# RWKV groups 3 to 7: products with v, the last sum and the denominators' inverses made by GpSimd

## The diff under test

In groups 3 to 7 GpSimd multiplies `add` and `put` by `v` (into two new tiles, `add_v` and `put_v`), raises the finished denominators to the power of minus one in place of VectorE's reciprocal, and makes the last sum `prod + h` of the rows out. In groups 0 to 2 VectorE does these as before, writing the products into the new tiles. The factor 0.5 of the last sum is put into `ffn_Wv` by one multiplication in turn 0, in all groups. The first GpSimd work of a group needs the exponentials and `v` of that group and the end of the ratio of the group before; the power needs `den_made`, and VectorE's last multiplication waits for `den_turned`.

```diff
--- before.py
+++ after.py
@@ -1805,6 +1805,11 @@
         a_st, b_st, num, den = tb("a_st", BPG * W1T), tb("b_st", BPG * W1T), tb("num", GW), tb("den", GW)
         kk = [tb(f"kk{i}", GW) for i in range(CH_RWKV)]
         gate, prod = tb("gate", GW), tb("prod", GW)
+        add_v, put_v = tb("add_v", GW), tb("put_v", GW)
+        HELPED = 3
+        minus_one = tb("minus_one", 1)
+        added_v, put_by_v, halved, den_made, den_turned, minus_made = map(
+            sem, ("added_v", "put_by_v", "halved", "den_made", "den_turned", "minus_made"))
         ps_t = [bank(f"t{i}") for i in range(2)]
         ps_kvr = [bank(f"kvr{i}") for i in range(2)]
         ps_f = [bank(f"f{i}") for i in range(2)]
@@ -1935,29 +1940,42 @@
                     co.wait()
                     co.mark(nc.vector.tensor_tensor(b3(den[:, :]), b3(keep_), b3(b_st[:, :], W1T)[:, :, 0:T], ALU.mult))
                     yield
-                    co.mark(nc.vector.tensor_tensor(add, add, v, ALU.mult))
-                    yield
+                    if g < HELPED:
+                        co.mark(nc.vector.tensor_tensor(add_v[:, :], add, v, ALU.mult))
+                        yield
                     co.wait()
-                    co.mark(nc.vector.tensor_tensor(den[:, :], den[:, :], put, ALU.add))
+                    ins = nc.vector.tensor_tensor(den[:, :], den[:, :], put, ALU.add)
+                    if g < HELPED:
+                        co.mark(ins)
+                    else:
+                        ins.then_inc(den_made, 1)
                     yield
                     for i in range(BPG):
                         cols = slice(i * T, (i + 1) * T)
+                        if g >= HELPED:
+                            dve.wait_ge(added_v, FROM + g - HELPED + 1)
                         co.mark(nc.vector.tensor_tensor_scan(a_st[:, i * W1T + 1:(i + 1) * W1T], carry[:, cols],
-                                                             add[:, cols], 0.0, ALU.mult, ALU.add))
+                                                             add_v[:, cols], 0.0, ALU.mult, ALU.add))
                         yield
                     co.wait()
                     co.mark(nc.vector.tensor_tensor(b3(num[:, :]), b3(keep_), b3(a_st[:, :], W1T)[:, :, 0:T], ALU.mult))
                     yield
-                    co.mark(nc.vector.tensor_tensor(put, put, v, ALU.mult))
+                    if g < HELPED:
+                        co.mark(nc.vector.tensor_tensor(put_v[:, :], put, v, ALU.mult))
+                        yield
+                    else:
+                        dve.wait_ge(put_by_v, FROM + g - HELPED + 1)
+                    co.wait()
+                    co.mark(nc.vector.tensor_tensor(num[:, :], num[:, :], put_v[:, :], ALU.add))
                     yield
-                    co.wait()
-                    co.mark(nc.vector.tensor_tensor(num[:, :], num[:, :], put, ALU.add))
-                    yield
 
                 def output_ratio(g):
-                    co.mark(nc.vector.reciprocal(den[:, :], den[:, :]))
+                    if g < HELPED:
+                        co.mark(nc.vector.reciprocal(den[:, :], den[:, :]))
                     co.wait()
                     co.link(nc.vector.scalar_tensor_tensor(num[:, :], kvr["r"][g % 2][:, :], 1.0, num[:, :], ALU.add, ALU.mult))
+                    if g >= HELPED:
+                        dve.wait_ge(den_turned, FROM + g - HELPED + 1)
                     nc.vector.scalar_tensor_tensor(wkv[g % 2][:, :], num[:, :], 0.5, den[:, :], ALU.mult,
                                                    ALU.mult).then_inc(wkv_ready, 1)
 
@@ -1982,10 +2000,13 @@
                                                    ALU.mult).then_inc(prod_ready, 1)
 
                 def rows_out(g):
-                    dve.wait_ge(prod_ready, FROM + g + 1)
-                    nc.vector.scalar_tensor_tensor(group(y_tok, g), prod[:, :], 0.5, group(h_tok, g), ALU.mult,
-                                                   ALU.add).then_inc(y_out, 1)
-                    yield
+                    if g < HELPED:
+                        dve.wait_ge(prod_ready, FROM + g + 1)
+                        nc.vector.tensor_tensor(group(y_tok, g), prod[:, :], group(h_tok, g), ALU.add).then_inc(y_out, 1)
+                        yield
+                    else:
+                        for _ in range(8):
+                            yield
                     dve.wait_ge(y_out, FROM + g + 1)
                     for t in range(TPG):
                         o = (g * TPG + t) * 6
@@ -2087,6 +2108,10 @@
                              front_x(0) if n == GROUPS + 1 else iter(()), front_added(2, 3) if n == GROUPS + 1 else iter(()))
                     if n == GROUPS + 1:
                         together(front_x(1))
+                    if n == 0:
+                        dve.wait_ge(loaded, FROM + 32)
+                        nc.vector.tensor_scalar(mats["ffn_Wv"][:, :], mats["ffn_Wv"][:, :], 0.5, None,
+                                                ALU.mult).then_inc(halved, 1)
                     if n < GPP:
                         gathered_in(n)
                 dve.wait_ge(stats_done, FROM + TILES)
@@ -2229,6 +2254,29 @@
                             bounds_check=ROWS0 - 1).then_inc(gathered[t % GB], 16)
                 env["renew_semaphores"](pool)
 
+                def times_v(g):
+                    _, put, add, _ = (ex[g % 2][:, i * GW:(i + 1) * GW] for i in range(KINDS))
+                    pool.wait_ge(exped, FROM + g + 1)
+                    pool.wait_ge(kvr_sb, FROM + 3 * g + 3)
+                    pool.wait_ge(wkv_ready, FROM + g)
+                    nc.gpsimd.tensor_tensor(add_v[:, :], add, kvr["v"][g % 2][:, :], ALU.mult).then_inc(added_v, 1)
+                    nc.gpsimd.tensor_tensor(put_v[:, :], put, kvr["v"][g % 2][:, :], ALU.mult).then_inc(put_by_v, 1)
+                    pool.wait_ge(den_made, FROM + g - HELPED + 1)
+                    nc.gpsimd.tensor_tensor(den[:, :], den[:, :], minus_one[:, :].broadcast_to([P, GW]),
+                                            ALU.pow).then_inc(den_turned, 1)
+
+                def rows_added(g):
+                    pool.wait_ge(prod_ready, FROM + g + 1)
+                    nc.gpsimd.tensor_tensor(group(y_tok, g), prod[:, :], group(h_tok, g), ALU.add).then_inc(y_out, 1)
+
+                nc.gpsimd.memset(minus_one[:, :], -1.0).then_inc(minus_made, 1)
+                pool.wait_ge(minus_made, FROM + 1)
+                for n in range(HELPED + 1, GROUPS + 3):
+                    if n - 1 < GROUPS:
+                        times_v(n - 1)
+                    if n - 3 >= HELPED:
+                        rows_added(n - 3)
+
             @block.tensor
             def _(pe):
                 def turn(src, g, ready, bank_, read, done):
@@ -2291,6 +2339,7 @@
                         turn(y_tok, n + 1, rows1, ps_t[0], xa_ready, fm1_ps)
                     if n == 2:
                         pe.wait_ge(loaded, FROM + 32)
+                        pe.wait_ge(halved, FROM + 1)
                     if 0 <= n - 2 < GROUPS:
                         feed_in(n - 2, range(0, 3))
                     if 0 <= n - 1 < GROUPS:
```

## The program it belongs to

```python
def _wkv(time_decay, time_first, k, v):
    ...
    def step(carry, kv_t):
        aa, bb, pp = carry
        kk, vv = kv_t
        ww = time_first + kk
        p = jnp.maximum(pp, ww)
        e1 = jnp.exp(pp - p)
        e2 = jnp.exp(ww - p)
        out = (e1 * aa + e2 * vv) / (e1 * bb + e2)
        ww2 = pp + w
        p2 = jnp.maximum(ww2, kk)
        e1b = jnp.exp(ww2 - p2)
        e2b = jnp.exp(kk - p2)
        return ((e1b * aa + e2b * vv, e1b * bb + e2b, p2), out)
...
rwkv = jax.nn.sigmoid(r) * _wkv(time_decay, time_first, k, v)
x = x + jnp.einsum('bto,co->btc', rwkv, att_Wo)
...
kk = jnp.square(jax.nn.relu(jnp.einsum('btc,hc->bth', xk2, ffn_Wk)))
kv = jnp.einsum('bth,ch->btc', kk, ffn_Wv)
rkv = jax.nn.sigmoid(jnp.einsum('btc,oc->bto', xr2, ffn_Wr)) * kv
return x + rkv
```

## Baseline

| what | value |
|---|---|
| time, median of 3 (lowest, highest) | 1238.99 us (1238.88, 1240.56) |
| the profiled execution's own time, its span | 1243.84 us, 1242.0 us |
| VectorE busy | 783.4 us (63%) |
| TensorE matmul busy | 894.0 us (72%) |
| ScalarE busy | 629.8 us (51%) |
| GpSimd busy | 513.1 us (41%) |

### Its profile

One profiled execution on the slowest core, in us unless ns is written; L12 is line 12 of the kernel. 1 busy time (PEld: TensorE's weight loads), 2 busy tenths in 40 slices (PEclk: granted clock), 3 DMA queues, 4 the chain that ended last, 5 costly groups with the idle time before them and its releaser, 6 DMA issues. The chain is left out here.

```text
span 1242.0 us, 19811 instructions
## 1 busy us (share of the span) xinstructions
PE 894.0 (72%) x5650; PEld 689.5 (56%) x5652; DVE 783.4 (63%) x2423; ACT 629.8 (51%) x1304; POOL 513.1 (41%) x634
## 2 busy tenths in 40 slices
PE   3896766664439999939874566677668999999910
PEld 2633555553328889929863233444456977777710
DVE  5489589897765657304767599998867411006436
ACT  4355677774733234414332566776765645555500
POOL 0003555554146666644773775000005662036055
PEclk9998577776559999969997768879777999999965
DMA  7950000001501136436643111000031132223032
GB/s 210 289 157 1 1 0 0 0 0 37 204 28 44 47 121 194 141 116 178 162 126 98 48 45 35 1 0 1 1 130 52 54 112 81 60 75 96 27 92 61
DMA packets 133844, 97.00 MB, mean 78 GB/s; under 512 B 11648, under 2 KB 125696, under 8 KB 132736
## 3 DMA queue, kind: packets, MB, share of 16 engines
q1 hardware_dynamic: 121472, 70.79, 19.1%
q0 software_dynamic: 12288, 25.19, 7.2%
HBM read 45.61 MB, written 50.33 MB: 77 GB/s over the span
## 5 line engine op out<-in xcount | busy, mean ns | idle before, releaser
L1110 POOL DMA_INDIRECT e_xs<-h_tok,rows_of x128 | 128.5, 1004 | 104.4 <-DVEq L1571 37.1
L739 ACT ACTIVATE mask<-ps_q,k_neg 128x256 bf16<-128x256 f32 x256 | 101.0, 489 | 34.9 <-PE ps_q L853 34.9
L1123 POOL DMA_INDIRECT e_got<-e_ys,e_rows_of x64 | 65.6, 1026 | 127.0 <-DMA e_ys<-e_y_rows 108.1
L1259 PE MATMUL e_ps_gu<-e_w_all,e_x_turned 128*128 x384 | 97.1, 398 | 14.4 <-DVE e_hidden L1729 13.8
L1738 DVE COPY e_y_rows<-e_ps_y 128x512 f32<-128x512 f32 x20 | 13.8, 692 | 138.0 <-PE e_ps_y L1307 138.0
L853 PE MATMUL ps_q<-q_parts,pick 128*128 (+1 forms) x256 | 56.6, 360 | 51.9 <-DVE mask L651 46.3
L1442 ACT ACTIVATE e_hidden<-e_ps_up 128x512 f32<-128x512 f32 x80 | 47.8, 598 | 84.2 <-PE e_ps_up L1289 84.2
L1259 PEld LDWEIGHTS e_ps_gu<-e_w_all,e_x_turned 128*128 128x128 f32 x384 | 72.9, 200 | 25.0 <-issue 16.1
L2226 POOL DMA_INDIRECT c_got<-e_ys,rows_of x64 | 71.2, 1113 | 36.1 <-issue 19.2
L1110 POOL DMA_INDIRECT e_xs<-h_tok,e_rows_of x64 | 65.7, 1026 | 49.4 <-issue 17.1
L1437 ACT ACTIVATE e_hidden<-e_ps_gu 128x512 f32<-128x512 f32 x48 | 28.7, 599 | 111.9 <-PE e_ps_gu L1259 111.9
(11 more groups left out here) (402 smaller groups left out, 2513.6 us busy)
## 6 DMA issues: line engine op xcount, KB each, us to landing
e_x_rows<-e_xs SPq DMA_DIRECT2D x68, 256.0 KB, 2.9
e_ys<-e_y_rows SPq DMA_DIRECT2D x68, 256.0 KB, 2.3
e_xs<-zeros SPq DMA_DIRECT2D x2, 6144.0 KB, 34.2
e_w_all<-in_w SPq DMA_DIRECT2D x4, 1536.0 KB, 12.9
e_xs<-zeros SPq DMA_DIRECT2D x2, 2560.0 KB, 27.4
e_w_all<-in_w SPq DMA_DIRECT2D x4, 1024.0 KB, 11.0
x_tok<-in_x SPq DMA_DIRECT2D x4, 512.0 KB, 6.1
e_xs<-h_tok,rows_of POOLq DMA_INDIRECT x128, 2.2
```

What stands on the lines that cost most here:

```text
L739: last = nc.scalar.activation(mask[u][QS // 2 + j][keys][:, h * T:(h + 1) * T], psq[1][:, h * T:(h + 1) * T], ACT.Sign, bias=k_neg[u][:, k ...
L1110: nc.gpsimd.indirect_dma_start(out=xs[part], out_offset=bass.IndirectOffsetOnAxis(ap=rows_of[:, t * K + k:t * K + k + 1], axis=0), in_=til ...
L1123: nc.gpsimd.indirect_dma_start(out=got[t % GB][:, k * P:(k + 1) * P], out_offset=None, in_=ys[part], in_offset=bass.IndirectOffsetOnAxis(a ...
L1259: last = nc.tensor.matmul(ps_gu[n % 2][:, t * 2 * P:(t + 1) * 2 * P], x_turned[n % 2][:, t * P:(t + 1) * P], at(w_all, col, 2 * P), start= ...
```

## A guess before measuring

It took a loop through VectorE, TensorE and ScalarE, with the ratio on it, to bound the RWKV turns; wkv 2.0 us earlier in five turns saves 10 us, less about 1 us of costs: 1229 us, between 1216 and 1250.

## On the chip

Run time went up by 30.5%.

The changed kernel takes 1617.98 us (median of 9 runs, 1616.62 to 1624.5) beside 1240.85 us before (10 runs, 1238.88 to 1245.41). The ratio is 1.3047, 95% interval 1.3022 to 1.3071: 377 us slower. The forecast was 1229 us, between 1216 and 1250.

A forecast was written before the change was run, and what follows sets the result against it.

The forecast's parts named there:

- The price of the power: GpSimd's inverse of the denominators, priced by no row: guessed at 8 us, costing nothing to about 5, breaking even at about 10.
- strongest danger: A power of 14 us: wkv 4 us later in each of five turns, end at about 1259 us; slower given 0.26.
- The chain that makes the wait: From exponentials to wkv: 2.6 us, the power, 0.7 us; with 8 us wkv comes 2.0 us earlier in each turn.
- What a quick inverse is worth: TensorE's wait for wkv, 2.7 us a turn, counts; a power of 5 us would save 4 a turn, 20 in all.
- The products and the last sum: Moving two products spares VectorE about 1.3 us a turn before wkv; the last sum falls into slack.
- halving the weights: Putting the factor 0.5 into the weights, with a slower last sum at the tail, costs about 1 us.

## Review

### Why the prediction was wrong

The main cause: GpSimd's power of minus one takes 82.3 us for a 128x512 tile, and it lies on the path in each of five turns. VectorE stood still 379.0 us before `wkv` until a power ended, and TensorE 365.2 us before the attention's projection until that `wkv` came. With only the power moved to GpSimd the kernel took 1608.84 us, 367 of the 377 us; with the reciprocal alone put back on VectorE it took 1251.89 us.

**The price of the power: wrong, and the step that failed.** The forecast had no row for the power, took 8 us as a guess, and named 14 us as its strongest danger. It measured 82.3 us, ten times the guess. A multiplication of the same operands in the same place takes 1.36 us, so it is the operation. It goes by the column, 0.159 us each: 128 of the 512 columns took 21.04 us, and the kernel with the power of these alone 1314.18 us. VectorE's reciprocal of the whole tile takes 3.35 us. A guess chosen in the middle of the values at which the sum comes out well had no ground in the profile, and the range of 1216 to 1250 us put on it was far too narrow: it held the unknown term to about 12 us.

**The chain that makes the wait: right in kind, too short at both ends.** The forecast had `wkv` follow the exponentials by 2.6 us, the power and 0.7 us, free below 5 us and even at about 10. With 82.3 us in it, that chain gives 85.6 us where a turn took 13.3, and 5 x 72.3 = 362 us: the mechanism holds, and the price alone accounts for nearly all of the loss. In the changed kernel the power started 3.1 to 5.2 us after the start of the denominators' scans, largely as GpSimd's products slowed down VectorE's instructions beside them, and `wkv` itself took 1.7 us instead of 0.7 in three turns, beside GpSimd's last sum. With the power alone on GpSimd neither is there: from the end of the denominators' sum to the start of `wkv` 9.2 us passed in one turn before (9.2 to 10.8 in the others), 5 x (82.3 - 9.2) = 366 us (363 with each turn's own number), and that kernel cost 367.

**What a quick inverse is worth: wrong.** The forecast read from a total of 18.8 us in seven waits of TensorE's weight loads for `wkv` that 2.7 us a turn were on the path, and that with a power of 5 us some 20 us would be won. That total ranges over the whole kernel: in the stretch of the five changed turns the loads waited 5.5 us and the matmuls 1.2 us, and 9.9 us of the matmuls' 12.1 us are one wait in the turn of the first group. With the reciprocal simply left out of the five turns, the kernel before took 1238.27 us beside 1240.85, about 4 us less by the ratio (0.9969), for 16.7 us of VectorE's time. VectorE is busy 90 us of 100 in this stretch (786 to 886 us), and still most of what it is spared turns into waiting: its waits for TensorE's projection grew from 3.5 to 15.1 us, as TensorE is at feed-forward chunks when `wkv` comes, and those for ScalarE's exponentials from 5.1 to 6.4.

**The products and the last sum: wrong in sign.** The forecast counted 1.3 us a turn for the products and found the last sum in slack. With the products alone on GpSimd the kernel took 1245.5 us beside 1240.85 (ratio 1.0032); with the last sum there too 1251.89 beside 1241.61. VectorE is spared two products of 0.68 us a turn, but what it does beside them takes 1.8 to 2.1 us longer: its two scans 2.30 us instead of 1.27 and the multiplication behind them 1.50 instead of 0.69, or, in the turn of group 3, sixteen weighted sums 6.31 instead of 4.29. Over five turns that is 9.6 us lost for 6.8 us spared. The last sum slows a mix (a blend that VectorE makes for the feed-forward layer) from 0.75 to 1.78 us, and where it is on GpSimd the next block starts 4.1 us later, besides its own 0.6. The forecast allowed about 1 us for it and for halving the weights.

**TensorE's clock: a small part at most.** The granted clock was 0.60 over 785 to 1300 us after, between the levels of 1.2 and 2.4 GHz, against 0.85 over 786 to 886 us before; TensorE waited for `wkv` some 73 us in every turn before it went on. Past the block nothing of it is lost: from the start of the next block to the end the kernel before took 323.3 us and the changed one 320.9. Within the block, with the power alone moved, the power's length less the time that passed there before gives 363 to 366 us for five turns, and 367 were measured, without a term for the clock.

### What to carry to other kernels

An operation that no row prices is not to be guessed inside the range in which the change pays: look for the bound at which it loses, ask what speaks for its being below, and widen the range if nothing does. Before a saving is counted, look at who waits for the result in exactly the turns that change, at the matmuls and not the weight loads alone: here 16.7 us of the stretch's busiest engine were worth about 4. Elementwise work moved from VectorE to GpSimd is not free even where GpSimd is idle, if it runs beside VectorE's instructions with two inputs in SBUF: here two products that spared VectorE 1.36 us a turn cost it 1.8 to 2.1. It is also worth asking what still runs on GpSimd at the end of a block: here a last sum left there went with 4.1 us more of idle time.

### What the runs showed of the hardware

- GpSimd's elementwise pow in f32 took 82.23 us on 128x512 and 21.04 us on 128x128, in all kernels alike: 0.159 us a column, where a multiplication took 1.26 to 1.36 us for 512 columns, 2.5 to 2.7 ns a column. The Trainium skill says in the page "GPSIMD Engine Reference", at its head, that GpSimd is the wrong choice for ordinary elementwise arithmetic, VectorE being roughly twice as fast; for the products the traces agree (1.26 us against 0.68), and for the inverse the factor is 25 (82.2 against 3.35 us).
- VectorE's instructions with two tensors in SBUF and GpSimd's products slow each other down when they run together: 0.75 to 1.78 us (mix), 0.69 to 1.50 (multiplication), 1.27 to 2.30 (two scans), 4.29 to 6.31 (sixteen sums of 128x128) and 0.17 to 1.12 (an instruction of 128x8) on VectorE, 1.26 to 1.73 on GpSimd. The same page's section "8. Key points" says that GpSimd shares its SBUF interfaces with VectorE, in contention with VectorE's instructions that have two SBUF inputs; for products and sums the traces agree. For the power they agree at its start alone: with nothing but the power on GpSimd, the pair of scans in which it began took 2.06 us instead of 1.27, and the mixes and `num` beside it later kept 0.75 and 0.68 us.
- Where GpSimd's last elementwise instruction of the block ended some 1 us before VectorE's last, the next block began 4.74 us after VectorE's last instruction; with that sum on VectorE it was 0.60 us, in four kernels each. What GpSimd does in those 4 us no view shows, and the cause stays open.
